# Dense feed-forward: the down products in three fp32r terms, taken by inner tile

## The diff under test

The down products are made of three fp32r terms, like the up products. ScalarE rounds each product to `h_hi`, VectorE subtracts to get `h_lo`, and `w2` is split at the start of the stage. The down products go by inner tile `f` over all four row tiles. The low parts stand on VectorE behind the routing pieces (`route_c` is cut into `route_c` and `route_d`). The next up piece waits for the product instead of the finished `h`. GpSimd makes most of the low part of `w1`, the bf16 triangle and the low part of `w2` at the start. xT and h have one buffer each; buffers move, and the loads of the first experts' weights start at other points.

```diff
+                def downs(b, parts):
+                    if 0 in parts:
+                        need(pe, out_ready, 2 * b.i)
+                    for f in parts:
+                        pe.wait_ge(h_ready, b.i * FC + f + 1)
+                        for t in range(TPB):
+                            for h, w in ((h_hi, w2_hi), (h_hi, w2_lo), (h_lo, w2_hi)):
+                                last = pe.matmul(down[t // 2][:, (t % 2) * C:(t % 2 + 1) * C],
+                                                 h[:, f, t * P:(t + 1) * P], w[:, f, :],
+                                                 start=(f == 0 and t % 2 == 0 and h is h_hi and w is w2_hi),
+                                                 stop=(f == FC - 1 and h is h_lo), skip_group_check=True)
+                            if f == FC - 1 and t % 2 == 1:
+                                last.then_inc(down_ready, 1)
...
                 def up(b, f):
-                    need(pe, h_ready, b.i * FC + f - 1)
+                    need(pe, prod_ready, b.i * FC + f - 1)
...
                 def silus(b, f):
                     act.wait_ge(up_ready, b.i * FC + f + 1)
                     need(act, h_ready, b.i * FC + f - 1)
                     act.activation(silu[f % 2][:], up2[f % 2][:], ACT.Silu).then_inc(silu_ready, 1)
+                    act.wait_ge(prod_ready, b.i * FC + f + 1)
+                    act.activation(h_hi[:, f, :], silu[f % 2][:], ACT.Copy).then_inc(h_hi_ready, 1)
...
                 def product(b, f):
                     dve.wait_ge(silu_ready, b.i * FC + f + 1)
-                    need(dve, down_ready, 2 * (b.i - 1))
-                    dve.tensor_tensor(hT[b.odd][:, f, :], up1[f % 2][:], silu[f % 2][:], ALU.mult)\
+                    dve.tensor_tensor(silu[f % 2][:], up1[f % 2][:], silu[f % 2][:], ALU.mult).then_inc(prod_ready, 1)
+
+                def lo(b, f):
+                    dve.wait_ge(h_hi_ready, b.i * FC + f + 1)
+                    if first(b) and f == FC - FC * C // BLK:
+                        dve.wait_ge(pool_set, FC + 1)
+                    dve.tensor_tensor(h_lo[:, f, :], silu[f % 2][:], h_hi[:, f, :].bitcast(F32), ALU.subtract)\
                        .then_inc(h_ready, 1)
...
                     product(b, 0)
                     if more:
                         route_a(b.plus(1))
+                    lo(b, 0)
                     product(b, 1)
                     if more:
                         route_b(b.plus(1))
+                    lo(b, 1)
                     product(b, 2)
                     if more:
                         route_c(b.plus(1))
+                    lo(b, 2)
                     product(b, 3)
                     if more:
-                        lo_xT(b.plus(1))
-                    if not more:
+                        route_d(b.plus(1))
+                    else:
                         tokens_of(0)
                         x_indices(0)
+                    lo(b, 3)
+                    product(b, 4)
+                    if more:
+                        lo_xT(b.plus(1))
+                    else:
                         tiles_of(1)
-                    product(b, 4)
+                    lo(b, 4)
                     product(b, 5)
                     if more >= 2:
                         ln_stats(b.plus(2))
+                    lo(b, 5)
...
+                    if more:
+                        downs(b, range(FC))
+                    else:
+                        downs(b, [0, 1, 2])
                         pe.wait_ge(cum_read, NBLK)
                         turn_rows(0)
-                    downs(b, 1)
-                    if not more:
+                        downs(b, [3, 4])
                         turn_rows_tail(0)
+                        downs(b, [5])
```

In the first block the order on TensorE changes too:

```diff
                     up(b, 0)
                     pe.wait_ge(const_in, 16 * N_CONST)
                     logits(b)
-                    up(b, 1)
-                    up(b, 2)
-                    up(b, 3)
-                    pe.wait_ge(w1_split, 3)
+                    for f in range(1, FC):
+                        up(b, f)
+                    pe.wait_ge(pool_set, FC)
                     ranks(b)
-                    up(b, 4)
+                    pe.wait_ge(pool_set, FC + 1)
+                    downs(b, [0, 1])
                     turn_x(b.plus(1))
-                    up(b, 5)
+                    downs(b, [2])
                     logits(b.plus(1))
-                    downs(b, 0)
-                    downs(b, 1)
+                    downs(b, [3, 4, 5])
                     ranks(b.plus(1))
```

More of the change, by code:

```diff
@@ L140 @@
     xln: object
-    xT: object
+    w1: object
     xT_hi: object
@@ L154, in sb @@
         return ctx.enter_context(nc.sbuf_tensor(f"{tag}_{name}", shape, dt))
[L156 to L159, removed]
+    xin, xres = [sb(f"xin{b}", [P, TPB, C]) for b in range(2)], [sb("xres0", [P, TPB, C])]
+    with nc.sbuf_tensor(f"{tag}_w1", [P, CC, 2 * F], F32) as w1:
+        pass
+    xres.append(sb("xres1", [P, TPB, C]))
+    xout = [sb(f"xout{b}", [P, TPB, C]) for b in range(2)]
+    return DenseBuffers(xin, xres, sb("xln1", [P, TPB, C]), w1, sb("xT_hi1", [P, CC, BLK], FR),
+                        sb("xT_lo1", [P, CC, BLK], FR), [sb(f"silu{b}", [P, BLK]) for b in range(2)], xout,
                         [sb(f"gates_out{b}", [P, TPB, E]) for b in range(2)], [sb(f"cum{b}", [E, BLK]) for b in range(2)])
@@ L188, in ffn @@
         xT_lo_0 = early(0, "xT_lo0", [P, CC, BLK], FR)
[L189 to L195, removed]
+        xT = early(0, "xT", [P, CC, BLK])
+        xT_hi_0 = early(0, "xT_hi0", [P, CC, BLK], FR)
+        w1_hi = early(1, "w1_hi", [P, CC, 2 * F], FR)
+        w1_lo = early(1, "w1_lo", [P, CC, 2 * F], FR)
+        h_hi = early(2, "h_hi", [P, FC, BLK], FR)
+        w2_lo = early(2, "w2_lo", [P, FC, C], FR)
+        arriving = ExitStack()
+        arriving.enter_context(nc.sbuf_tensor(f"{tag}_before_w2", [P, FC * (BLK - C)], F32))
+        w2 = arriving.enter_context(nc.sbuf_tensor(f"{tag}_w2", [P, FC, C], F32))
+        arriving.close()
+        h_lo = early(3, "h_lo", [P, FC, BLK], FR)
+        w2_hi = early(3, "w2_hi", [P, FC, C], FR)
         for area in reversed(areas):
             area.close()
-        held_w = [sb(f"held_w{k}", [P, n]) for k, n in enumerate((5 * TPB * C, FC * BLK + 2 * CC * BLK, 2 * CC * 2 * F,
-                                                                  FC * BLK + FC * C))]
+        held_w = [sb(f"held_w{k}", [P, n]) for k, n in enumerate((4 * TPB * C + TPB * BLK // 2, 2 * CC * 2 * F,
+                                                                  FC * BLK + FC * C, FC * BLK + FC * C))]
         xin, xres, silu, xout, gates_out, cum_sb = own.xin, own.xres, own.silu, own.xout, own.gates_out, own.cum_sb
         xln = [xln_0, own.xln]
-        xT = [xT_0, own.xT]
         xT_hi = [xT_hi_0, own.xT_hi]
         xT_lo = [xT_lo_0, own.xT_lo]
-        hT = [hT_0, hT_1]
-        w1 = hT[0][:].rearrange("p f n -> p (f n)").rearrange("p (c f) -> p c f", c=CC)
-        assert FC * BLK == CC * 2 * F
+        w1 = own.w1[:]
         def w1_piece(w, k):
-            return w.rearrange("p c (h f) -> p c h f", h=2)[:, :, :, P * k:P if k == 0 else F]
+            return w.rearrange("p c (h f) -> p c h f", h=2)[:, :, :, P * k[0]:P * (k[-1] + 1)]
         carry = sb("carry", [E, 1])
@@ L240, in ffn @@
         erow = sb("erow", [P, NG, CH])
+        with nc.sbuf_tensor(f"{tag}_tri_f", [P, TPB, BLK], F32) as tri_f:
+            pass
         cend_all = sb("cend_all", [P, E, NT])
@@ L287, in ffn @@
         pad_kept = sem("pad_kept")
-        pads_set = sem("pads_set")
         vec = sem("vec")
@@ L304, in ffn @@
         silu_ready = sem("silu_ready")
+        prod_ready = sem("prod_ready")
+        h_hi_ready = sem("h_hi_ready")
         h_ready = sem("h_ready")
@@ L312, in ffn @@
         w_in = [sem(f"w_in{k}") for k in range(GRP)]
-        e_vec = sem("e_vec")
-        unused_set = sem("unused_set")
+        pool_set = sem("pool_set")
         held = sem("held")
@@ L359, in _ @@
                 sp.dma_start(erow[:], a["erow"]).then_inc(e_const_in, 16)
-                sp.wait_ge(pads_set, 2)
+                sp.wait_ge(held, 2)
                 sp.dma_start(xtab[TOK:TOK + P, :], zrow[:]).then_inc(pad_kept, 16)
@@ L398, in turn @@
                     need(sp, out_ready, 2 * (b.i - 1))
+                    if isinstance(b.i, int) and b.i == 1:
+                        sp.wait_ge(pool_set, FC - 1)
                     sp.dma_start(xres[b.odd][:], token_major(src, b.i)).then_inc(xres_in[b.odd], 16)
@@ L419, in _ @@
                 load_expert(0)
+                sp.wait_ge(up_ready, NBLK * FC)
                 load_expert(1)
-                sp.wait_ge(up_ready, NBLK * FC)
-                load_expert(2)
                 keep_out(Blk(NBLK // 2 - 1, 1))
                 sp.wait_ge(down_ready, 2 * NBLK)
+                load_expert(2)
                 load_expert(3)
@@ L446, in _ @@
```

(101 more changed lines are left out.)

6 lines of the change are left out of this document (2 added, 4 removed).

## The program it belongs to

```
x = x + 0.5 * ffn(layernorm(x))          # 16*512 rows of 256
x = x + attention(layernorm(x))
x = x + 0.5 * ffn(layernorm(x))

def ffn(x):
    h = x @ shared_w1.T                  # 256 -> 2*768
    x1, x2 = split(h)
    shared_out = (x1 * silu(x2)) @ shared_w2.T     # 768 -> 256
    gates = softmax(x @ wg.T)            # 64 experts
    w, idx = top_k(gates, 8)             # normalised to sum 1
    ...                                  # each expert takes its first 160 rows
    return shared_out + combined
```

## Baseline

| what | value |
|---|---|
| time, median of three (lowest to highest) | 3631.16 us (3630.6 to 3633.98) |
| profiled execution | 3628.38 us, its span 3626.7 us |
| busy in the span: TensorE, VectorE, ScalarE, GpSimd | 94%, 48%, 34%, 39% |
| ScalarE, SiLU of 128x512 | 599 ns |
| ScalarE, rounding copy of 128x1024 to fp32r | 1053 ns |
| ScalarE, load of a function table | 1283 ns |
| VectorE, product of 128x512 | 689 ns |
| VectorE, low part of 128x1024 (subtract) | 1216 ns |

### Its profile

How to read it: one execution, slowest core, us unless ns; L and a number is a source line. 1 busy time by engine, 2 the same in 40 slices (tenths; PEclk the granted TensorE clock), 3 DMA queues, 4 the chain that set the end, 5 groups by cost and what they waited for, 6 DMA issues and landing times. The chain is left out here.

```text
span 3626.7 us, 58627 instructions
## 1 busy us (share of the span) xinstructions
PE 3405.1 (94%) x21064; PEld 2878.7 (79%) x21064; DVE 1757.8 (48%) x5881; ACT 1241.4 (34%) x2160; POOL 1420.0 (39%) x1459
## 2 busy tenths in 40 slices
PE   7999999999999779899899999979999999999998
PEld 6888879999999646666666666648888889999998
DVE  5555533232332257777777677745555432333332
ACT  3333311111111135555555565543333311111111
POOL 0000024555554456666666566510000045555553
PEclk9999999999999779999999999989999999999999
DMA  3222258888887256556655655632222377788884
GB/s 123 71 73 77 78 195 289 268 263 265 266 264 267 38 127 148 146 140 149 153 139 142 150 145 143 149 110 79 78 78 78 92 268 265 262 266 266 264 269 136
DMA packets 270752, 614.57 MB, mean 169 GB/s; under 512 B 55792, under 2 KB 178736, under 8 KB 253360
## 3 DMA queue, kind: packets, MB, share of 16 engines
q1 hardware_dynamic: 233136, 553.71, 48.3%
q0 software_dynamic: 37376, 57.71, 8.3%
HBM read 404.02 MB, written 71.99 MB: 131 GB/s over the span
## 5 line engine op out<-in xcount | busy, mean ns | idle before, releaser
L594 PE MATMUL d_up<-d_e_xT,d_held_w 128*128 128x160 f32 x6144 | 866.4, 299 | 1.5 <-ACT d_e_xT L750 1.3
L594 PEld LDWEIGHTS d_up<-d_e_xT,d_held_w 128*128 128x128 f32 x6144 | 842.6, 190 | 3.6 <-issue 2.4
L455 POOL TENSOR_TENSOR d_e_unused<-d_e_unused 128x1 f32<-128x1 f32 x192 | 51.2, 267 | 1532.1 <-DVE d_cum_idx L904 983.4
L1796 DVE CUSTOM_DVE_ANT_0 at_ring<-at_ring,at_mask 128x512 f32<-128x512 f32 (+3 forms) x1024 | 491.0, 510 | 265.2 <-PE at_ring L1477 263.5
L955 DVE TENSOR_TENSOR d_e_hT<-d_up,d_e_silu 128x480 f32<-128x480 f32 x256 | 168.2, 657 | 864.7 <-ACT d_e_silu L759 864.6
L604 PE MATMUL d_down<-d_e_hT,d_held_w 128*128 128x160 f32 x3072 | 440.6, 300 | 6.0 <-DVE d_e_hT L955 2.0
L604 PEld LDWEIGHTS d_down<-d_e_hT,d_held_w 128*128 128x128 f32 x3072 | 423.3, 190 | 12.8 <-issue 12.8
L1630 ACT ACTIVATE at_prob<-at_score 128x512 f32<-128x512 f32 (+1 forms) x704 | 373.2, 561 | 127.1 <-PE at_score L1524 122.9
L759 ACT ACTIVATE d_e_silu<-d_up 128x480 f32<-128x480 f32 x256 | 146.3, 571 | 761.4 <-PE d_up L594 761.4
L1477 PE MATMUL at_ring<-at_stacks 96*128 96x512 f32 (+3 forms) x1024 | 322.9, 370 | 87.2 <-DMA at_stacks<-at_parts 61.3
L1477 PEld LDWEIGHTS at_ring<-at_stacks 96*128 96x128 f32 x1024 | 191.2, 205 | 246.4 <-DMA at_stacks<-at_parts 71.9
(11 more groups left out here) (204 smaller groups left out, 5163.9 us busy)
## 6 DMA issues: line engine op xcount, KB each, us to landing
d_held_w<-in_experts SPq DMA_DIRECT2D x128, 2304.0 KB, 10.1
at_stacks<-at_parts SPq DMA_DIRECT2D x768, 128.0 KB, 2.4
xtab<-d_xln SPq DMA_DIRECT2D x32, 512.0 KB, 3.4
at_rot_ks<-at_lat_k SPq DMA_DIRECT2D x128, 128.0 KB, 2.1
at_rot_qs<-at_lat_q SPq DMA_DIRECT2D x128, 128.0 KB, 2.1
d_xin<-in_x SPq DMA_DIRECT2D x16, 512.0 KB, 5.4
d_xres<-in_x SPq DMA_DIRECT2D x16, 512.0 KB, 4.6
x<-d_xout SPq DMA_DIRECT2D x16, 512.0 KB, 3.1
```

Of the source, the lines that this page charges most:

```text
L594: last = pe.matmul(dst[:, j * CAP:(j + 1) * CAP], e_w1[k][:, c, o:o + P], e_xT[:, c, k, :], start=(c == 0), stop=(c == CC - 1))
L1796: last = dve.tensor_tensor_reduce(w[:, j * width:(j + 1) * width], w[:, j * width:(j + 1) * width], mask[:, BLK - width:BLK], -1.0, 3.0e38 ...
```

## A guess before measuring

TensorE was taken to bound the dense stages. Gains of 15 us in 28 middle blocks, about 2.5 us in each stage's last block and say 1 us in the first made about 22 us: 3609 us, range 3586 to 3626.

## Measured

New time over old: 1.0044, so close to no change.

The changed kernel takes 3645.21 us (3641.18 to 3651.57) against 3630.36 us (3627.85 to 3633.98) for the kernel before in the same runs: a ratio of 1.0044 (95% interval 1.0032 to 1.0057). It is slower, where 3609 us were forecast. The profiled execution has a span of 3640.3 us, 13.6 us more than before.

A forecast was written before the change was run, and what follows sets the result against it.

The forecast's parts named there:

- The saving on TensorE: Down products of each block: 72 fp32r products at 0.119 us take 8.6 us instead of 10.46, 1.9 us less per block.
- The wait in the middle blocks: Up piece 4 waits about 1.4 us for product 2 in every block that routes the next; no later piece waits.
- The middle blocks: Dense stages: 1.9 us saved less 1.4 us waited leaves 0.5 us per middle block, 15 us over 28 blocks.
- The end of the dense stages: Last block of each dense stage: no routing, waits for its gathered rows anyhow, keeps about 2.5 us.
- The first block: First block of each dense stage: loses a wait for ranks, gains one for the next ranks, say 1 us gained.
- The strongest way to a slower kernel: ScalarE and VectorE chain delays product 2 by 2.5 us, not 1.4, giving 3645 us; slower by over 0.2% had chance 0.08.

## Afterwards

### Why the prediction was wrong

The main cause of the measured outcome: the new down products do save 1.7 us of 10.46 us in every block, 55 us in 32 blocks, but the rounding copies and low parts that go with them lengthened a chain on ScalarE and VectorE that TensorE had been meeting with no slack, and a wait of 1.46 us in each middle block took most of the saving. Moved loads at the start of the expert stages and slower first blocks, 13.9 and 10.1 us in the traces, turned the rest into a loss. With the exponentials of the routing put ahead of the new rounding copy in all blocks but the first, and nothing else, the kernel took 3600.94 us, 0.75% less than before the change. With only the expert counts loaded ahead of the weights it took 3627.68 us, as before the change. With both, and the setup work of GpSimd back on VectorE, it took 3586.5 us.

- **The saving on TensorE, right.** Forecast were 8.6 us for the 72 products of a block, from 0.119 us a step in the attention stage; measured were 8.74 us.
- **The wait in the middle blocks, right.** The fifth of the six up pieces (piece 4) was forecast to wait 1.4 us for VectorE's product, because the exponentials move behind an earlier product and its rounding copy; it waited 1.46 us. No later piece was to wait, and in these blocks none did. With the exponentials ahead of the copy TensorE waited for nothing from 181 to 460 us.
- **The middle blocks, nearly right.** Forecast was a gain of 0.5 us each, 15 us in 28 blocks; 26 of them gained 10.6 us.
- **The end of the dense stages, wrong.** The step that failed is that the last block of each stage "waits for its gathered rows anyhow, and keeps about 2.5 us", with nothing to pay behind it. The stretch from the last ranks to the second expert group grew by 7.6 and 6.3 us. The change put the third expert's weights into the place of the rounded products, so their load had to wait for the last down product; the table of counts, issued behind it, then came behind two loads of 2304 KB instead of one and landed 21.0 us after its issue instead of 14.1. In VectorE's program the wait for this table stands ahead of products that were ready: VectorE waited 13.88 us (4.99 us before), and TensorE stood 8.94 us and then ran at a granted clock of 0.50 for some us. With the counts loaded first, the same stretches were 3.3 and 3.6 us shorter than before the change, so the last blocks do keep such a gain where nothing is paid behind them. The change's account named the moved loads; who waits behind them was not followed.
- **The first block, wrong.** The step said that it loses a wait for ranks and gains one for the next ranks, a gain of 1 us; it lost 5.4 and 4.7 us. In the first stage the wait of 6.03 us for the first ranks did go, and one of 4.04 us came for the next; but the up pieces between, which had not waited, now waited 2.89, 0.45 and 0.82 us for products of VectorE. These waits were put at nothing. Two explanations failed: with the setup subtractions on VectorE the kernel took 3645.95 us, with the old order of the first block 3651.39 us, with both 3650.52 us in one execution. What is left by elimination, and not shown, is the chain with its copies and low parts.
- **The strongest way to a slower kernel** named the right time, 3645 us, by the wrong way: the wait in the middle blocks did not grow to 2.5 us. That the time agrees is luck.

Together: a forecast gain of 22 us against 13.6 us more in the profiled executions. The ends of the dense stages make 13.9 + 5 = 19 us of the difference, the first blocks 10.1 + 2 = 12 us, the middle blocks 4 us.

### What to carry to other kernels

Before a product is made faster, see what the rest of the block was timed against: where a piece meets its producer with no slack, instructions put ahead of that producer, on whatever engine, come out of the gain; here 1.46 us of 1.7 us went that way. Put a new conversion behind the work that a third engine is waiting for; here the exchange of two instructions on ScalarE was worth some 43 us. And where buffers move, follow every load that moved with them to the engine that waits for what stands behind it in the queue; a wait of 4.99 us in the trace before, which cost TensorE next to nothing, was the place where 9 us more were paid.

### What the runs showed of the hardware

**VectorE stood while GpSimd worked.** While GpSimd subtracted (24.25 to 28.19 us), a VectorE product of 128x4 took 3.25 us, from 24.95 to 28.20, and with GpSimd free 0.16 us. While GpSimd cast the triangle (22.39 to 24.28 us), a low part of 128x512, begun at 22.77 us, took 2.06 us instead of 0.69 us. A product with one input in PSUM kept its 0.69 us at 21.38 us, during GpSimd's earlier subtractions. GpSimd in the changed kernel, in the timeline:

```profile
22.39 1.89 POOL L467 CAST d_tri<-d_tri_f 128x2048 bf16<-128x2048 f32 x1
24.25 3.94 POOL L469 TENSOR_TENSOR d_w_lo<-d_w,d_w_hi 128x1536 fp32r<-128x1536 f32 x1
```

The Trainium skill, "SBUF — State Buffer", section "SBUF: two separate sides", states that a GpSimd instruction and a VectorE instruction with two SBUF inputs take an exclusive lock on a shared pair of ports for the whole instruction, and the other "fully blocks". The trace agrees: the product ended 0.01 us after the subtraction.

**A function table cost ScalarE its 1.28 us and no more.** In the kernel with the exponentials ahead of the copy, SiLU ended at 277.75 us, the load ran from 277.77 to 279.05, and the exponentials began at 279.06 us. The Trainium skill, "ScalarE: Activation LUTs", section "What ACT_TABLE_LOAD costs", gives about 1283 ns and a drain of about 1380 ns beside it. The first figure agrees; the drain is not seen here, and the measurement decides.

**The clock.** After 8.94 us of idle TensorE in the changed kernel the granted clock was 0.50 (1.2 GHz), and 24 products took 5.85 us instead of 3.42 us; from 557 us it was 1.00 again. This wait cost about a quarter more than its own length.
